# Eight-core attention and token-mixing block: piece stores grouped, projections moved ahead of the first bias rows, and the work of finished sequences put in another order

## The chip, the cores and the metric

One Trainium2 chip. The program runs on 8 cores at once, each with its own four sequences of 256 tokens by 128 channels. The metric is device microseconds of the slowest core, as the median of several executions. A change of under about 2% can't be told from none.

## The reference, cut to what matters

```python
def attention(x):                       # x: 32 x 256 x 128, 16 heads of 8
    q, k, v = heads(x @ w_qkv + b_qkv)
    bias[h, t, s] = relu(rel(t - s) * w1 + b1) @ w2 + b2     # rel = sign * log1p(abs)
    attn = softmax(q @ k.T / sqrt(8) + bias)
    return (attn @ v) @ w_out + b_out

def mixing(x):                          # x_prev: the token before, zero for the first
    xr, xk = mu_r * x + (1 - mu_r) * x_prev, mu_k * x + (1 - mu_k) * x_prev
    return sigmoid(xr @ W_r.T) * (square(relu(xk @ W_k.T)) @ W_v.T)

x = layernorm(x + attention(x))
out = layernorm(x + mixing(x))
```

## The kernel before, in words

Everything is one launch with one instruction list for each engine, written out by hand, and semaphores between them. An engine runs its list in order, so an instruction that waits holds all that stand behind it. The list of an engine is the row of calls at the end of its block (for TensorE from L1152, ScalarE from L582, VectorE from L850, GpSimd from L472, the DMA issues of SyncE from L365).

Start. The position bias depends only on t - s. A table of it is made in one PSUM bank (`bias_table`, `largest`, `shift_table`) and cut into three bf16 pieces (`table_pieces`). Each piece is stored to DRAM (`store_piece(i)`), and shifted windows of it are loaded back into `win` (`load_windows(i, first, last, loaded)`) once that piece has landed. `bias(b, p)` starts the score rows of pair p of sequence b by 16 matmuls with an identity over `win`; the first two pairs need the first windows of all three pieces. Meanwhile `project_qk(b)` makes q and k of sequence b, ScalarE (`high_parts`) and VectorE (`low_parts`) split them into two parts, and for sequences 0 and 1 TensorE spreads the rows by `pick_rows(b, j)` and ScalarE copies them (`copy_rows`). For sequences 2 and 3 the spreading goes through DRAM (`store_parts`, `load_rows`). `project_v(0)` and `project_v(2)` make the values of two sequences each. `keep_clock(bank)` is a matmul over zeros into a free bank, to keep TensorE occupied.

Main stretch. 16 rounds, four for each of the four sequences. A round has two pairs of heads: `bias` twice and `scores(b, j)` on TensorE into two score tiles of two banks each, then `exp(b, 2j)` and `exp(b, 2j+1)` on ScalarE, one on each tile. The bias of a pair waits for the exp that last read its tile. `values(b, j)` multiplies the exponentials of one round by v.

Behind it, for each finished sequence g: `num_copy` (ScalarE), `attention_rows` (transposes on TensorE), `normalise` (VectorE), `transpose_o`, `oT_copy`, `project_o`, `add_residual`, `stats1`, `root(g, 0)` (a pow on GpSimd), `apply1`, `transpose_x1`, `x1T_copy`, then for g in 0 and 1 `difference` (GpSimd) and `mix_tokens` (VectorE), and for all `keys`, `key_squares`, `gates`, `tanh`, `mixed`, `gate`, `stats2`, `root(g, 1)`, `negate2` and `apply2` (ScalarE; for sequence 3 VectorE), and the store. Sequence 3 is done in two halves, (3, 0) and (3, 1). `check_low`, `check_both`, `check_all`, `count` and `judge` look whether any softmax sum left a safe range; then a second, general path would run, which this data doesn't take.

`behind(g, h)` names four banks for a finished sequence: for attention rows and projection, for transposes, for keys and mixed values, for gates. For g of 0 to 2 the gates share bank 6 with the transposes, so `transpose_o(g)` waits until `tanh(g - 1)` has read the gates:

```python
            return bank[5], bank[6], bank[7], bank[6]
...
                elif g != B - 1:
                    pe.wait_ge(th_ready, done(g) - 1)
```

Of the kernel before, what the change touches and what calls it, by code (L numbers as in the profile page):

```python
# [15 lines left out]
B = B_ALL // CORES  # L16
# [32 lines left out]
def program(nc, x_tok, xT_in, first_weights, pick_in, weights, rel_weights, bh_in, out_tok):  # L49
# [6 lines left out]
    with ctx:  # L56
# [101 lines left out]
        def behind(g, h=0):  # L158


            if g == B - 1:
                return (bank[1], bank[3], bank[0], bank[3]) if h == 0 else (bank[2], bank[4], bank[1], bank[4])
            return bank[5], bank[6], bank[7], bank[6]
# [156 lines left out]
        def _(sp):  # L320
# [23 lines left out]
            def store_piece(i):  # L344

                sp.wait_ge(pieces_ready, i + 1)
                sp.dma_start(bass.AP(pieces_dram, i * SHIFTS * NREL, [[P, QUADS], [NREL, SHIFTS], [1, NREL // QUADS]]), pieces[:, i, :]).then_inc(pieces_stored[i], DMA)
# [18 lines left out]
            store_piece(1)  # L366
            load_windows(0, 0, 2, 0)
            store_piece(2)
# [36 lines left out]
        def _(pool):  # L405
# [71 lines left out]
            difference(0)  # L477
            root(0, 1)
            root(1, 0)
            difference(1)  # L480
            root(1, 1)
            root(2, 0)
# [13 lines left out]
        def _(act):  # L496
# [89 lines left out]
            copy_rows(0, 1)  # L586
            exp(0, 0)
            exp(0, 1)
            copy_rows(0, 2)
            high_parts(2)  # L590
# [17 lines left out]
            exp(1, 5)  # L608
            high_parts(3)
            oT_copy(0)  # L610
# [9 lines left out]
            tanh(0)  # L620
            exp(2, 4)
            exp(2, 5)
            oT_copy(1)
            exp(2, 6)
            exp(2, 7)
            apply2(0)
# [7 lines left out]
            tanh(1)  # L634
            exp(3, 4)
            exp(3, 5)
            oT_copy(2)
            exp(3, 6)
            exp(3, 7)
            x1T_copy(2)  # L640
            num_copy(3, 0)
            num_copy(3, 1)
            key_squares(2)
            oT_copy(3, 0)
            tanh(2)
            oT_copy(3, 1)
            apply2(1)
            x1T_copy(3, 0)
# [25 lines left out]
        def _(dve):  # L674
# [184 lines left out]
            out_bias()  # L859
            low_parts(3)  # L860
            normalise(0)
# [4 lines left out]
            normalise(1)  # L866
            gate(0)
            stats2(0)
            add_residual(1)
            stats1(1)  # L870
            negate2(0)
            apply1(1)
            mix_tokens(1)
            normalise(2)
            gate(1)
            stats2(1)
            add_residual(2)
            stats1(2)
            negate2(1)
            apply1(2)  # L880
# [4 lines left out]
            add_residual(3, 1)  # L885
            check_low()
            apply1(3, 0)
            stats1(3, 1)
            check_both()
            apply1(3, 1)  # L890
            check_all()
            gate(2)
            stats2(2)
            gate(3, 0)
            negate2(2)
            judge()
            stats2(3, 0)
            gate(3, 1)
            apply2(3, 0)
            stats2(3, 1)  # L900
# [54 lines left out]
        def _(pe):  # L955
# [129 lines left out]
            def transpose_o(g, h=0):  # L1085
                pe.wait_ge(o_ready, done(g, h))
                if g == 0:

                    pe.wait_ge(rows_ready, SPREAD * NQ)
                elif g != B - 1:  # L1090

                    pe.wait_ge(th_ready, done(g) - 1)
                for u in tiles_of(g, h):
                    m = nc.tensor.transpose(behind(g, h)[1][:, u * P:(u + 1) * P], o_out[g % 2][:, u, :], ident[:])  # L1094
                m.then_inc(oT_ps, 1)

            def project_o(g, h=0):
                pe.wait_ge(oT_ready, done(g, h))
                if g >= B:
                    pe.wait_ge(s1_ready, done(g) - 1)  # L1100
                for u in tiles_of(g, h):
                    m = nc.tensor.matmul(behind(g, h)[0][:, u * C:(u + 1) * C], oT[g % 2][:, u * P:(u + 1) * P], wo, start=True, stop=True)  # L1102
                m.then_inc(y_ps, 1)
# [25 lines left out]
            def gates(g, h=0):  # L1129
                xt, to = x1T[g % 2], behind(g, h)[3]  # L1130
                for u in tiles_of(g, h):
                    if g in MIXED:
                        m = nc.tensor.matmul(to[:, u * C:(u + 1) * C], token_mix[0][:, u * P:(u + 1) * P], wrT, start=True, stop=True)
                        continue
                    nc.tensor.matmul(to[:, u * C:(u + 1) * C], xt[:, 1 + u * P:1 + (u + 1) * P], w_cur[:, 0, :], start=True, stop=False)
                    m = nc.tensor.matmul(to[:, u * C:(u + 1) * C], xt[:, u * P:(u + 1) * P], w_prev[:, 0, :], start=False, stop=True)
                m.then_inc(r_ps, 1)
# [21 lines left out]
            keep_clock(bank[0])  # L1159
            pick_rows(0, 0)  # L1160
            pick_rows(0, 1)
            keep_clock(bank[0])
            bias(0, 0)
            bias(0, 1)
            scores(0, 0)
            project_qk(2)
            project_v(0)
# [32 lines left out]
            project_qk(3)  # L1200
            transpose_o(0)
            values(1, 1)
            bias(1, 6)
# [15 lines left out]
            gates(0)  # L1219
# [4 lines left out]
            mixed(0)  # L1224
            values(2, 1)
            bias(2, 6)
            bias(2, 7)
            scores(2, 3)
            project_o(1)
            values(2, 2)  # L1230
# [11 lines left out]
            gates(1)  # L1242
# [4 lines left out]
            mixed(1)  # L1247
            values(3, 1)
            bias(3, 6)
            bias(3, 7)  # L1250
            scores(3, 3)
            project_o(2)
            values(3, 2)
            transpose_x1(2)
            values(3, 3)
            attention_rows(3, 0)
            attention_rows(3, 1)
            keys(2)
            transpose_o(3, 0)
            gates(2)  # L1260
            project_o(3, 0)
            transpose_o(3, 1)
            project_o(3, 1)
            mixed(2)
            transpose_x1(3, 0)
# [97 lines left out]
```

## Time and profile before

| | |
|---|---|
| median of three executions | 99.49 us (98.47, 99.49, 99.81) |
| the profiled execution | 98.11 us |
| its span on the slowest core (core 4) | 96.3 us; the eight cores lie between 94.9 and 96.3 |
| mean granted TensorE clock | 0.917 on core 4, up to 0.937 on core 3 |
| busy on core 4 | TensorE 78.4 us (81%), ScalarE 55.2 (57%), VectorE 31.8 (33%), GpSimd 18.5 (19%) |
| the 32 exponentials | 31.0 us, 1021 ns each |
| bias matmuls, score matmuls, value matmuls | 19.3, 8.4 and 18.9 us of TensorE |

Times in the profile are from the start of the span of one core. The granted clock is a share of TensorE's full 2.4 GHz; the records of this kernel hold the levels 1.0 (2.4 GHz) and 0.5 (1.2 GHz), and a mean between them is a stretch that has both.

### The profile page before, as it was taken

The numbers are of one execution on the slowest core, as the hardware profiler recorded it, in microseconds if no ns is written. First come the engines' busy times: TensorE is split into PE (matmuls) and PEld (weight loads), VectorE is DVE, ScalarE is ACT, GpSimd is POOL, SyncE is SP. The second block draws the span as 40 slices with busy tenths as digits, with TensorE's granted clock in tenths as the row PEclk, the third lists the DMA queues.
The fourth block names the chain that finished last, engine by engine and source line by source line (L and its number), as shares of the span: only waits on it lengthen the run. The fifth ranks groups of instructions, "written<-read, shape, count | busy, mean of one in ns | idle before, by whom it ended". The sixth has DMA issues, their size and how long they took to land.

```text
span 96.3 us, 2125 instructions; the slowest of 8 cores (94.9 to 96.3 us)
## 1 busy us (share of the span) xinstructions
PE 78.4 (81%) x836; PEld 45.3 (47%) x836; DVE 31.8 (33%) x133; ACT 55.2 (57%) x93; POOL 18.5 (19%) x59
## 2 busy tenths in 40 slices
PE   6999849999999994299999999999999459768000
PEld 3478418635656652144542665544565128446000
DVE  4261600560031000600520606531525614578820
ACT  6833618688658869011609858888866534625300
POOL 5708900000004600000020200222002200122220
PEclk9999999999999999655579999999999999999755
DMA  0783458979194000095840000010000000010120
GB/s 8 142 212 103 121 123 229 213 288 327 28 287 135 6 0 7 6 358 94 256 157 3 7 0 3 7 57 1 0 7 0 0 0 0 0 54 0 60 62 10
DMA packets 6406, 8.12 MB, mean 84 GB/s; under 512 B 984, under 2 KB 5144, under 8 KB 6392
## 3 DMA queue, kind: packets, MB, share of 16 engines
q1 hardware_dynamic: 6392, 7.94, 29.1%
q8 instruction: 8, 0.13, 0.5%
q14 instruction: 6, 0.05, 0.2%
HBM read 5.22 MB, written 2.72 MB: 82 GB/s over the span
## 4 chain that ended last, share of the span: by engine, by line
PE 57%; ACT 12%; DVE 10%; DMA 7%; issue 6%; POOL 3%; POOLq 1%; SPq 0%; DVEq 0%; ACTq 0%
PE score L1040 16%; PE bank L1068 13%; PE score L1053 8%; ACT p_all L534 7%; DMA pieces_dram<-pieces 5%; POOL rstd L470 3%; PE bank L1003 3%; PE bank L1102 3%; DMA win<-pieces_dram 2%; PE bank L1014 2%; PE bank L1081 2%; DVE st L757 2%; PE bank L1094 1%; DVE x L772 1%; ACT L499 1%
## 5 line engine op out<-in xcount | busy, mean ns | idle before, releaser
L534 ACT ACTIVATE p_all<-score 128x1024 f32<-128x1024 f32 x32 | 31.0, 1021 | 18.2 <-PE score L1053 18.1
L1040 PE MATMUL score<-win,three 96*32 96x512 bf16 x256 | 19.3, 409 | 2.1 <-DMA win<-pieces_dram 1.4
L1068 PE MATMUL bank<-p_all,v_aug 128*32 128x256 f32 x256 | 18.9, 416 | 0.0
L470 POOL TENSOR_TENSOR rstd<-var,neghalf 128x2 f32<-128x2 f32 (+1 forms) x10 | 6.4, 637 | 44.4 <-DVE var L766 44.4
L1040 PEld LDWEIGHTS score<-win,three 96*32 96x32 bf16 x256 | 6.4, 102 | 11.3 <-issue 4.1
L1068 PEld LDWEIGHTS bank<-p_all,v_aug 128*32 128x32 f32 x256 | 7.0, 115 | 5.8 <-issue 1.9
L1053 PEld LDWEIGHTS score<-qk_rows 32*128 32x128 f32 x128 | 5.0, 190 | 7.4 <-issue 5.3
L1053 PE MATMUL score<-qk_rows 32*128 32x256 f32 x128 | 8.4, 338 | 0.0
L455 POOL TENSOR_TENSOR xb<-x_all,bo_row 128x256 f32<-128x256 f32 x4 | 2.8, 739 | 17.9 <-DVE bo_row L740 17.9
L714 DVE SCALAR_TENSOR_TENSOR q_parts<-bank,w_first,q_parts 128x256 fp32r<-128x256 f32 x3 | 1.4, 483 | 11.8 <-ACT k_parts L522 11.8
L527 ACT ACTIVATE qk_rows<-bank 128x512 fp32r<-128x512 f32 x8 | 4.7, 601 | 1.1 <-PE bank L1003 1.1
L725 DVE COPY v_aug<-bank 128x128 f32<-128x128 f32 x8 | 1.8, 282 | 10.6 <-PE bank L1014 10.6
L1094 PE MATMUL bank<-ident,o_out 128*128 128x128 f32 x7 | 1.8, 339 | 3.3 <-DVE o_out L750 3.3
L962 PE MATMUL score<-const-float32-0.0 128*128 128x256 f32 x10 | 4.5, 536 | 0.0
L802 DVE SCALAR_TENSOR_TENSOR xT<-xT,w_all,x1T 128x256 f32<-128x256 f32 x4 | 1.8, 480 | 7.4 <-POOL xT L464 7.4
L989 PE MATMUL bank<-xT,w_first 128*128 128x256 f32 x12 | 4.2, 481 | 0.0
L435 POOL MEMSET v_aug<- 128x1024 f32 x4 | 3.6, 956 | 2.4 <-DVE pieces L704 2.4
L786 DVE TENSOR_TENSOR x<-bank,xb 128x256 f32<-128x256 f32 x3 | 1.3, 424 | 8.3 <-PE bank L1102 8.3
L958 PE MATMUL score<-const-float32-0.0 128*128 128x512 f32 (+1 forms) x4 | 2.9, 880 | 0.8 <-PEq L1357 0.8
L772 DVE TENSOR_SCALAR x<-x,mv,rstd 128x128 f32<-128x128 f32 x8 | 2.5, 344 | 3.1 <-POOL rstd L470 3.1
L1003 PE MATMUL bank<-q_parts,pick 32*128 32x256 f32 x16 | 3.2, 306 | 0.1
L809 DVE SCALAR_TENSOR_TENSOR u<-th,bank 128x256 f32<-128x256 f32 x3 | 1.3, 418 | 5.9 <-PE bank L1142 5.9
(139 smaller groups left out, 109.8 us busy)
## 6 DMA issues: line engine op xcount, KB each, us to landing
win<-pieces_dram SPq DMA_DIRECT2D x11, 126.0 KB, 3.7
q_parts_dram<-q_parts SPq DMA_DIRECT2D x2, 512.0 KB, 4.1
k_parts_dram<-k_parts SPq DMA_DIRECT2D x4, 256.0 KB, 4.1
qk_rows<-q_parts_dram SPq DMA_DIRECT2D x2, 512.0 KB, 5.2
qk_rows<-k_parts_dram SPq DMA_DIRECT2D x2, 512.0 KB, 5.8
x_all<-x_tok SPq DMA_DIRECT2D x1, 512.0 KB, 5.8
xT<-xT_in SPq DMA_DIRECT2D x1, 384.0 KB, 5.8
out<-x SPq DMA_DIRECT2D x3, 128.0 KB, 1.8
```

The lines of the kernel that those rows point to most:

```text
L435: pool.memset(v_aug[b][:], 0.0).then_inc(fills_made, 1)
L470: pool.tensor_tensor(rstd[i][g % 2][:, us], var[i][g % 2][:, us], neghalf[:, us], ALU.pow).then_inc(rstd_ready[i], 1)
L527: nc.scalar.activation(qk_rows[b][:, :, j, :].bitcast(FP32R), pick_bank[j % 2][:].rearrange("p (c t) -> p c t", c=2), ACT.Copy).then_inc(r ...
L534: nc.scalar.activation(p_pair(b, p).rearrange("p h a t -> p (h a t)"), score[p % 2][:], ACT.Exp).then_inc(exp_ready, 1)
L772: a = nc.vector.tensor_scalar(to[:, u, :], tile[:, u, :], mv[i][g % 2][:, u, 0:1], rstd[i][g % 2][:, u:u + 1], ALU.subtract, ALU.mult)
L958: nc.tensor.matmul(bank[0][:, 0:columns], zeros[:, 0:P], zeros[:, 0:columns], start=True, stop=True)
L962: nc.tensor.matmul(free[:, 0:T], zeros[:, 0:P], zeros[:, 0:T], start=True, stop=True)
L989: m = nc.tensor.matmul(qk_bank[b][:, c * T:(c + 1) * T], wqkv[:, c * C:(c + 1) * C], xT[:, b, :], start=True, stop=True)
L1003: m = nc.tensor.matmul(pick_bank[j % 2][:, c * T:(c + 1) * T], pick[r:r + QH * DH, c, part, :], parts[c][b][r:r + QH * DH, part, :], start ...
L1040: nc.tensor.matmul(score[e][q * SHIFTS:(q + 1) * SHIFTS, h * NT * T:(h + 1) * NT * T], three[:, :], window(2 * p + h, q), start=True, stop ...
L1053: m = nc.tensor.matmul(score[e][:, (h * NT + a) * T:(h * NT + a + 1) * T], qk_rows[b][r:r + ROWS, 1, j, a * P:(a + 1) * P].bitcast(FP32R), ...
L1068: m = nc.tensor.matmul(value_bank[g * VC:(g + 1) * VC, c * T:(c + 1) * T], v_aug[b][:, a, j * QH + g, :], p_all[b % 2][:, j * QH + g, a, : ...
```

## The change

Five edits, none of which adds or drops work. (1) SyncE stores the third piece directly after the second, ahead of the first window load. (2) TensorE runs `project_qk(2)` and `project_v(0)` ahead of the first bias rows, and not between the first scores and the second round; ScalarE's `high_parts(2)` moves up with them. (3) Around sequence 3's projection: TensorE runs `transpose_o(0)` and `values(1, 1)` ahead of `project_qk(3)`, ScalarE `oT_copy(0)` ahead of `high_parts(3)`, VectorE `normalise(0)` ahead of `low_parts(3)`. (4) The gates of sequences 0 to 2 go to bank 5. Their wait moves from `transpose_o` to `project_o`, `gates` gains a wait for `normalise(g + 1)`, and `gates`, `mixed`, `tanh`, `gate`, `stats2` and `apply2` of finished sequences come later on their engines; GpSimd's list follows. (5) In the last round `values(3, 3)` and the attention rows of sequence 3 run ahead of `transpose_x1(2)`, and the ends of all four lists are put in another order.

```diff
-            return bank[5], bank[6], bank[7], bank[6]
+            return bank[5], bank[6], bank[7], bank[5]
...                                                  SyncE
             store_piece(1)
+            store_piece(2)
             load_windows(0, 0, 2, 0)
-            store_piece(2)
...                                                  GpSimd
             difference(0)
+            root(1, 0)
             root(0, 1)
-            root(1, 0)
             difference(1)
+            root(2, 0)
             root(1, 1)
-            root(2, 0)
...                                                  ScalarE
+            high_parts(2)
             exp(0, 0)
...
+            oT_copy(0)
             high_parts(3)
-            oT_copy(0)
...
             key_squares(0)
-            tanh(0)
...
             oT_copy(1)
+            tanh(0)
             exp(2, 6)
             exp(2, 7)
-            apply2(0)
...
             key_squares(1)
-            tanh(1)
+            apply2(0)
             exp(3, 4)
             exp(3, 5)
             oT_copy(2)
+            tanh(1)
             exp(3, 6)
             exp(3, 7)
-            x1T_copy(2)
             num_copy(3, 0)
             num_copy(3, 1)
+            x1T_copy(2)
+            oT_copy(3, 0)
+            oT_copy(3, 1)
             key_squares(2)
-            oT_copy(3, 0)
             tanh(2)
-            oT_copy(3, 1)
+            x1T_copy(3, 0)
             apply2(1)
-            x1T_copy(3, 0)
...                                                  VectorE
+            normalise(0)
             low_parts(3)
-            normalise(0)
...
             normalise(1)
+            add_residual(1)
+            stats1(1)
             gate(0)
             stats2(0)
-            add_residual(1)
-            stats1(1)
+            apply1(1)
             negate2(0)
-            apply1(1)
             mix_tokens(1)
             normalise(2)
-            gate(1)
-            stats2(1)
             add_residual(2)
             stats1(2)
+            gate(1)
+            apply1(2)
+            stats2(1)
             negate2(1)
-            apply1(2)
             normalise(3, 0)
             normalise(3, 1)
             add_residual(3, 0)
             stats1(3, 0)
             add_residual(3, 1)
+            stats1(3, 1)
             check_low()
             apply1(3, 0)
-            stats1(3, 1)
+            apply1(3, 1)
             check_both()
-            apply1(3, 1)
-            check_all()
             gate(2)
             stats2(2)
+            check_all()
             gate(3, 0)
+            stats2(3, 0)
             negate2(2)
+            gate(3, 1)
+            stats2(3, 1)
             judge()
-            stats2(3, 0)
-            gate(3, 1)
             apply2(3, 0)
-            stats2(3, 1)
             apply2(3, 1)
...                                                  TensorE, in transpose_o, project_o and gates
-                elif g != B - 1:
-                    pe.wait_ge(th_ready, done(g) - 1)
...
+                if g and g != B - 1:
+                    pe.wait_ge(th_ready, done(g) - 1)
...
+                if g < 2:
+                    pe.wait_ge(o_ready, done(g + 1))
...                                                  TensorE
             project_qk(1)
-            keep_clock(bank[0])
+            project_qk(2)
             pick_rows(0, 0)
             pick_rows(0, 1)
+            project_v(0)
             keep_clock(bank[0])
+            keep_clock(bank[1])
             bias(0, 0)
             bias(0, 1)
             scores(0, 0)
-            project_qk(2)
-            project_v(0)
...
-            project_qk(3)
             transpose_o(0)
             values(1, 1)
+            project_qk(3)
...
             keys(0)
-            gates(0)
...
             transpose_o(1)
-            mixed(0)
             values(2, 1)
+            gates(0)
...
             project_o(1)
+            mixed(0)
...                  (the same again for gates(1) and mixed(1), one sequence later)
             values(3, 2)
-            transpose_x1(2)
             values(3, 3)
             attention_rows(3, 0)
             attention_rows(3, 1)
+            transpose_x1(2)
+            transpose_o(3, 0)
+            transpose_o(3, 1)
+            project_o(3, 0)
             keys(2)
-            transpose_o(3, 0)
+            project_o(3, 1)
             gates(2)
-            project_o(3, 0)
-            transpose_o(3, 1)
-            project_o(3, 1)
+            transpose_x1(3, 0)
             mixed(2)
-            transpose_x1(3, 0)
             keys(3, 0)
```

## Rows read from the trace of the kernel before

**Rows 1.** The page, core 4: busy tenths and granted clock in 40 slices of 2.4 us

```profile
PE   6999849999999994299999999999999459768000
...
PEclk9999999999999999655579999999999999999755
```

**Rows 2.** Timeline of core 4 from 0 to 27 us: start, duration, engine, line, operation [idle before]

```profile
8.97 0.52 SPq L347 DMA_DIRECT2D pieces_dram<-pieces  x1
...
11.17 0.70 PE L962 MATMUL score<-const-float32-0.0 128*128 128x256 f32 x2
...
13.30 1.14 PE L1040 MATMUL score<-win,three 96*32 96x512 bf16 x16 [1.43 <-DMA win<-pieces_dram]
```

**Rows 3.** The chain that ended last, core 4, behind the first scores: start, duration, what

```profile
14.88 1.06 PE bank L989 x4
15.95 0.89 PE bank L1014 x8
```

**Rows 4.** Timeline of core 4 from 0 to 27 us, the first three rounds' exponentials

```profile
14.92 1.94 ACT L534 ACTIVATE p_all<-score 128x1024 f32<-128x1024 f32 x2 [2.60 <-PE score L1053]
...
18.95 1.94 ACT L534 ACTIVATE p_all<-score 128x1024 f32<-128x1024 f32 x2
...
22.12 1.94 ACT L534 ACTIVATE p_all<-score 128x1024 f32<-128x1024 f32 x2 [0.74 <-PE score L1053]
```

**Rows 5.** Core 3 by stretches of 1 us; the number ahead of the DMA share is the clock

```profile
15.00:16.00 1.00, 1.00 (x4) 0.82 (x3) 0.00 (x0) 1.00 (x2) 0.00 (x0) 0.50 0.49 178
```

**Rows 6.** Timeline of core 4 from 27 to 56 us: exponentials and VectorE around sequence 3's projection

```profile
36.10 1.94 ACT L534 ACTIVATE p_all<-score 128x1024 f32<-128x1024 f32 x2 [0.93 <-PE score L1053]
...
38.80 0.48 DVE L714 SCALAR_TENSOR_TENSOR q_parts<-bank,w_first,q_parts 128x256 fp32r<-128x256 f32 x1 [8.73 <-ACT k_parts L522]
...
39.97 0.42 DVE L750 TENSOR_TENSOR o_out<-bank,rsum 128x256 f32<-128x256 f32 x1
...
45.48 1.94 ACT L534 ACTIVATE p_all<-score 128x1024 f32<-128x1024 f32 x2 [3.92 <-PE score L1053]
...
50.41 1.94 ACT L534 ACTIVATE p_all<-score 128x1024 f32<-128x1024 f32 x2 [3.00 <-PE score L1053]
...
53.49 1.94 ACT L534 ACTIVATE p_all<-score 128x1024 f32<-128x1024 f32 x2 [0.37 <-PE score L1053]
```

**Rows 7.** Core 4 by stretches of 1 us, where the clock falls

```profile
39.00:40.00 1.00, 0.00 (x0) 0.00 (x0) 0.96 (x4) 0.00 (x0) 0.00 (x0) 0.67 0.00 0
```

**Rows 8.** The chain that ended last, core 4, in the rounds of sequence 2

```profile
55.67 0.44 PE bank L1133 x4
...
57.89 0.45 PE bank L1142 x4
58.34 1.00 PE bank L1068 x16
59.34 0.87 PE score L1040 x16
...
62.28 1.00 PE score L1040 x16
```

**Rows 9.** Timeline of core 4 from 56 to 76 us: the last step of sequence 0

```profile
62.85 0.88 ACT L565 ACTIVATE x<-s,shift,rstd 128x128 f32<-128x128 f32 x2 [0.23 <-DVE shift L826]
```

**Rows 10.** Timeline of core 4 from 74 us to the end

```profile
74.04 1.94 ACT L534 ACTIVATE p_all<-score 128x1024 f32<-128x1024 f32 x2 [0.91 <-PE score L1053]
...
76.19 0.69 POOL L470 TENSOR_TENSOR rstd<-var,neghalf 128x2 f32<-128x2 f32 x1 [1.80 <-DVE var L766]
...
77.94 1.07 PE L1068 MATMUL bank<-p_all,v_aug 128*32 128x256 f32 x16
...
79.99 0.26 DVE L748 RECIPROCAL rsum<-score 128x16 f32<-128x16 f32 x1 [2.47 <-PE score L1081]
...
81.87 0.26 ACT L547 ACTIVATE oT<-score 128x128 f32<-128x128 f32 x1
...
92.39 0.34 DVE L772 TENSOR_SCALAR x<-s,mv,rstd 128x128 f32<-128x128 f32 x1 [0.73 <-POOL rstd L470]
```

More of the change, by code:

```diff
@@ L589, in _ @@
             copy_rows(0, 2)
-            high_parts(2)
             exp(0, 2)
@@ L1241, in _ @@
             keys(1)
-            gates(1)
             bias(3, 4)
@@ L1246, in _ @@
             transpose_o(2)
-            mixed(1)
             values(3, 1)
+            gates(1)
             bias(3, 6)
@@ L1252, in _ @@
             project_o(2)
+            mixed(1)
             values(3, 2)
-            transpose_x1(2)
             values(3, 3)
```

## The prediction

> **What bounds the kernel now.** I read the page's slices first. TensorE is busy in nine tenths or more of nearly every slice from the seventh on, with a hole in the slices that begin at 36 and 38.4 us, and the granted clock falls to half right behind that hole and again at the very end [rows 1]. The fast part of the kernel is thus a loop of TensorE and ScalarE, and the slow parts are the start, that hole with the low clock behind it, and the end.
>
> Then I list the starts of the exponentials, two for each of 16 rounds. They are the beat of the kernel: a pause on the path shows as a longer interval between two of them. On core 4 the first starts at 14.92 and the next rounds at 18.95 and 22.12 [rows 4], later ones at 36.10, 45.48, 50.41 and 53.49 [rows 6], the last at 74.04 [rows 10]. The shortest interval is 3.08 us (50.41 to 53.49), 3.17 with a copy of rows in it (18.95 to 22.12). There the chain goes exp, exp, second bias, scores, exp. Everything above that is TensorE's own work or a stall. The 15 intervals take 59.1 us, the start 14.9, and from 74.04 to the end of the 96.3 us span are 22.3.
>
> **Start.** SyncE stored the third piece only at 8.97, behind a window load that itself waited for the first piece, and the other window loads came behind it [rows 2]. It is free right after the second store, at about 7.6 (two stores from 6.4, 0.6 each), so the third piece and the windows that need it come some 1.4 us earlier: about 11.9 to 12.4 in place of 13.30. But TensorE is now given work for that time. Before, its last keep-clock matmul went out at 11.17 and took 0.43 of the queue, so 1.70 us were empty until the bias rows of 13.30 [rows 2]. `project_qk(2)` and `project_v(0)` fill them: 4 matmuls of 0.22 (0.87) and 8 of 0.11 (0.89, [rows 3]), 1.76 us, and the number of keep-clock matmuls ahead of the bias stays three. TensorE reaches the bias at 13.3 again, and I take 0 for the head. Bounds: 1.0 us less if the queue packs better than I add, 0.5 more if a window is late. The window loads move as a group by 1.4 us and the second round needs its windows 0.9 earlier, so they aren't late.
>
> **First interval.** Behind the first scores the two projections no longer stand. The interval was 4.03 (14.92 to 18.95), with 1.06 and 0.89 of projections in it [rows 3, 4]. Without them the exp chain binds, as in the next interval, 3.17. Gain 0.86. `high_parts(2)` on ScalarE (two of 0.47) goes in front of the first exp, where it waited 2.60 us [rows 4], so it costs nothing. If that cover were gone it would be 0.86. VectorE's `v_heads(0)` and `low_parts(2)`, and behind them the DRAM stores of sequence 2's parts, come about 4 us earlier; they share the DMA engines with window loads whose need lies 1 us or more behind their landing.
>
> **The hole.** The interval from 36.10 to 45.48 is 9.38 us [rows 6]. TensorE ended its scores at 36.1, made `project_qk(3)`, and then waited for `o_out`, which VectorE wrote at 39.97: it stood behind `low_parts(3)` (38.80), and that behind ScalarE's `high_parts(3)`, queued behind two exponentials of 1.02 [rows 6]. The attention rows that `normalise(0)` needs had been in PSUM since 33.8. With `normalise(0)` first, `o_out` is there at about 34.7, before TensorE asks. The new interval is the sum of TensorE's list: `transpose_o(0)` 0.37, `values(1, 1)` 1.00, `project_qk(3)` 1.06, two biases 0.87, scores 0.44, together 3.74, at full clock (values and biases as in [rows 8]; the projection as in [rows 3]). ScalarE needs two exponentials (1.94), `oT_copy(0)` 0.38 and `high_parts(3)` 0.86, which ends at about 3.4 into the interval, just under. `low_parts(3)` then takes VectorE 0.87 and ends as `project_o(0)` lands, so `add_residual(0)` isn't held. Gain 9.38 - 3.74 = 5.64. The rows of sequence 3 reach DRAM 1 us later in that frame and are needed 10 us on.
>
> **The clock.** The fall begins in the stretch from 39 to 40, with TensorE idle (granted 0.67, [rows 7]), and the low level of 1.2 GHz ends within the slice that begins at 48.2 [rows 1]. Without the hole I expect none. The interval behind it, 45.48 to 50.41, is 4.93 [rows 6]; at full clock its work is 2.96 of TensorE's, so the exp chain's 3.08 binds. Gain 1.85. The Trainium skill (TensorE: Matmul & The Clock Gate, section "HAM oscillation") prices a low stretch at half its length; as an estimate by that page the ten low microseconds here cost 5.0, which with the 3.3 us hole is 8.3 where my two terms say 7.5, and the sum would be 0.8 lower. The trace's intervals differ from it because part of the slow matmuls lies under the exponentials.
>
> **Gates and mixed values.** `gates(g)` (0.44) leaves the interval of keys and `mixed(g)` (0.45) leaves the next one, where gates take its place [rows 8]. The interval of keys was 4.07, all TensorE: twice 0.44 less. The next stays. `mixed` lands in the interval of `project_o(g + 1)`, which had slack: its biases took 1.00 in place of 0.87 waiting for an exp [rows 8]. So sequence 0's pair gives -0.44 and +0.32 (between 0 and 0.45). For sequence 1 the plus falls behind the last exponentials, in the tail. `apply2(0)`, 0.88 of ScalarE [rows 9], moves behind `key_squares(1)`, where it ends at 3.84 into an interval whose scores are ready at 3.63, so this interval shrinks by 0.23 and not 0.44; if `apply2(0)` overlapped more, the rest would come too. New waits: `project_o(1)` waits for `tanh(0)`, which ScalarE ends 0.4 us before; behind it would queue `mixed`, `values` and the biases. `gates(0)` waits for `normalise(1)`, long done. VectorE's `gate(0)` and `stats2(0)` (1.9 us) now stand ahead of `apply1(1)`, which ends 4.47 into the interval; TensorE asks for it at 4.43. Cost nothing, but this cover is thin: up to 0.5.
>
> **The tail.** Let 0 be the start of the last exp pair (74.04). Before, values(3, 3) stood behind `transpose_x1(2)` and began at 3.90, and VectorE's first reciprocal for sequence 3 at 5.95 [rows 10]. Now values begin at 2.1 (after `project_o(2)` 0.64, `mixed(1)` 0.45 and a round of values 1.00), and attention rows are ready at 4.0. But VectorE is then the late one: in its list stand `stats1(2)` (until 2.07), `gate(1)` (0.9), `apply1(2)` (0.6), `stats2(1)` (1.0), and `negate2(1)`, which waits for a pow of 0.69 on GpSimd [rows 10]. That gives 5.3 for the reciprocal: 0.65 gained of the 1.8. Next, ScalarE's `oT_copy(3, 0)` stood at 81.87, that is 7.83, behind `key_squares(2)` [rows 10]; without that it runs at 6.25, and `add_residual(3, 0)` starts at 7.1 in place of 8.66, another 0.9. From there VectorE's list is nearly full: the last `apply2` was 9.7 us later (92.39, [rows 10]), and in the new order, with both `stats1` together and the gate of (3, 1) ahead of `judge`, I add up 9.0, 0.7 less. Tail: 2.3 gained, ends 0 and 3.
>
> **Sum.** 0.86 + 5.64 + 1.85 + 0.44 - 0.32 + 0.23 + 2.29 = 11.0 us. Span 96.3 - 11.0 = 85.3. Around the span lie 98.11 - 96.3 = 1.8 us, so a profiled execution takes 87.1. The median of the runs shown is 1.4 above the profiled one (99.49 to 98.11); which core loses clock where differs from run to run, and I keep that difference: **88.5 us**.
>
> **Rivals.** (a) The tail gives nothing. VectorE's new waits eat what the early values give: `negate2(1)` and the pow ahead of `normalise(3, 0)` speak for it, the 1.5 us that `oT_copy(3, 0)` moves up against it. 88.5 + 2.3 = 90.8. Chance 0.14. (b) The low clock comes elsewhere on the slowest core. Core 3 had it from 15 us on [rows 5], behind the pause that now closes, and the tail keeps several pauses of 0.5 to 1 us. One more slow interval costs 1.85: 90.4. Chance 0.10. (c) The head gains what the windows gain, 1.4: 87.1. Chance 0.05. (d) The hole stays, because something else holds `transpose_o(0)`. It waits for `copy_rows(1, 3)` too, which ended at about 35.2, so little speaks for it. 88.5 + 7.5 = 96.0, chance 0.03. (e) Slower. The denser list has no pause long enough, yet the clock falls at the first thin cover and stays low through the rounds, as TensorE at 1.2 GHz becomes the bound of each. Its price is 1.85 a round; from six rounds on it has eaten the 11.0, and nine give 105. Against it: core 4 went through rounds with 3.08 intervals at full clock with the same small pauses [rows 1, 6]. Chance 0.02.
>
> **How the numbers follow.** My forecast has 0.66. The range of 86.3 to 91.2 takes it with the bounds of head and tail, and (a), (b) and (c); it leaves out (d), (e) and the far ends. A run of this kernel can't tell less than 2%, 2.0 us, from no change. Under 97.5 lie all cases but (e) and part of (d): faster 0.96, within 2% 0.02, slower 0.02.
>
> **What would show it.** First exp at about 14.9, second round 3.2 later. No TensorE pause over 1 us from 36 to 42 and a granted clock of 1.0 there. `o_out` of sequence 0 at about 33.7. Last exp pair at about 65.3. The reciprocal of (3, 0) comes on VectorE right behind a wait for GpSimd's pow, and the last `apply2` starts some 16.1 us behind the last exp pair's start, where it was 18.35. The forecast is wrong if the clock drops in the rounds, if exp pairs stay over 4 us apart in more than one place, or if TensorE waits for `tanh` in `project_o`.

## The result and the profile after

The changed kernel takes 90.65 us (median of four, 89.99 to 93.17), the one before beside it 99.65 (98.47 to 101.42). The ratio is 0.912, with a 95% interval of 0.889 to 0.935: faster, inside the range that was forecast, 2.15 us above the forecast itself. In some executions the cores of one die take longer at a lower clock; the ratios here and below leave these out, and none is given where too few were left. The profiled execution took 90.53 us with a span of 88.8 us on core 1.

The page of core 1 (busy tenths and granted clock, 40 slices of 2.2 us) against [rows 1]:

```profile
PE   6999998699999999999999999999999739988000
...
PEclk9999999975999999999999999999999995799995
```

The hole is gone and the stretch behind it is at full clock. In its place the clock falls twice for a short time, in the rounds of sequence 0 and in the tail. Core 0 has neither:

```profile
core 0: 86.6 us, clock 0.988
core 1: 88.8 us, clock 0.951
```

The start, timeline of core 0 (start, duration, engine, line, operation [idle before <- what ended it]); it answers to [rows 3] and [rows 4]:

```profile
6.41 1.75 SPq L347 DMA_DIRECT2D pieces_dram<-pieces  x3
...
6.64 1.91 PE L989 MATMUL bank<-xT,w_first 128*128 128x256 f32 x4
8.35 1.06 PE L962 MATMUL score<-const-float32-0.0 128*128 128x256 f32 x2
9.21 1.15 PE L989 MATMUL score<-xT,w_first 128*128 128x256 f32 x4
...
11.82 1.16 PE L1014 MATMUL bank<-w_first,xT 128*128 128x128 f32 x8
...
12.81 1.03 PE L962 MATMUL score<-const-float32-0.0 128*128 128x256 f32 x4
...
13.78 1.05 PE L1040 MATMUL score<-win,three 96*32 96x512 bf16 x16
...
15.30 1.94 ACT L534 ACTIVATE p_all<-score 128x1024 f32<-128x1024 f32 x2 [1.57 <-PE score L1053]
...
18.47 1.94 ACT L534 ACTIVATE p_all<-score 128x1024 f32<-128x1024 f32 x2 [0.75 <-PE score L1053]
```

All three stores go out together. The bias matmuls at 13.78 no longer wait for a DMA: they follow the keep-clock matmuls directly. The list of TensorE sets the start. The second round comes 3.17 later.

The projections are the rows of L989. The first takes 1.91 here and the second 1.15, where 1.02 is the time at full clock, so TensorE was slow up to about 9.3 us (the granted clock on record says 1.00 all the while). On core 1 it became fast earlier:

```profile
8.35 0.65 PE L962 MATMUL score<-const-float32-0.0 128*128 128x256 f32 x2
8.85 1.02 PE L989 MATMUL score<-xT,w_first 128*128 128x256 f32 x4
```

This start of `project_qk(1)`, 9.21 or 8.85, differs from core to core and from execution to execution; it comes back in the experiments.

Around sequence 3's projection, timeline of core 0, against [rows 6]:

```profile
33.71 0.42 DVE L750 TENSOR_TENSOR o_out<-bank,rsum 128x256 f32<-128x256 f32 x1
...
35.52 0.44 PE L1091 MATMUL bank<-ident,o_out 128*128 128x128 f32 x2
...
35.62 1.94 ACT L534 ACTIVATE p_all<-score 128x1024 f32<-128x1024 f32 x2 [0.93 <-PE score L1053]
...
39.47 1.94 ACT L534 ACTIVATE p_all<-score 128x1024 f32<-128x1024 f32 x2 [0.57 <-PE score L1053]
...
42.55 1.94 ACT L534 ACTIVATE p_all<-score 128x1024 f32<-128x1024 f32 x2 [1.14 <-PE score L1053]
```

`o_out` is written by 34.13, 1.4 us before TensorE asks for it at 35.52. The interval that was 9.38 is now 3.85, and the next one 3.08.

Two rounds of sequence 2, the chain of core 1 (start, duration, what), against [rows 8]:

```profile
49.97 0.37 PE bank L1091 x2
50.34 1.00 PE bank L1068 x16
51.34 0.64 PE bank L1136 x4
51.98 0.98 PE score L1040 x16
```

The gates (L1136, L1133 before) stand behind the values now, and the same four matmuls take 0.64 where [rows 8] had 0.44. The bias behind them takes 0.98 where it took 0.87 behind values.

The tail, timeline of core 0, against [rows 10]:

```profile
66.22 1.94 ACT L534 ACTIVATE p_all<-score 128x1024 f32<-128x1024 f32 x2 [0.87 <-PE score L1053]
...
70.68 0.69 POOL L470 TENSOR_TENSOR rstd<-var,neghalf 128x2 f32<-128x2 f32 x1 [1.61 <-DVE var L766]
...
71.40 0.16 DVE L826 SCALAR_TENSOR_TENSOR shift<-mv,rstd 128x2 f32<-128x2 f32 x1 [0.80 <-POOL rstd L470]
71.48 0.25 DVE L748 RECIPROCAL rsum<-score 128x16 f32<-128x16 f32 x1
...
72.11 0.33 PE L1091 MATMUL score<-ident,o_out 128*128 128x128 f32 x1 [1.40 <-DVE o_out L750]
...
73.33 0.29 DVE L786 TENSOR_TENSOR x<-score,xb 128x128 f32<-128x128 f32 x1 [0.79 <-PE score L1102]
...
82.36 0.34 DVE L772 TENSOR_SCALAR x<-s,mv,rstd 128x128 f32<-128x128 f32 x1 [0.52 <-POOL rstd L470]
```

From the last exp pair to the reciprocal of (3, 0) are 5.26 us (it was 5.95), to `add_residual(3, 0)` 7.11 (8.66), to the last `apply2` 16.14 (18.35). VectorE waits 0.80 for the pow in `negate2(1)`, and TensorE 1.40 for `o_out` behind that. On core 1 the clock falls right behind this pause:

```profile
74.00:75.00 1.00, 1.00 (x5) 0.82 (x5) 0.58 (x2) 0.14 (x1) 0.00 (x0) 0.50 0.00 0
```

(stretch, its length, busy share of TensorE, weight loads, VectorE, ScalarE, GpSimd, then the granted clock.) That core's tail is 21.83 us, an undisturbed one 20.35 to 20.4. Its other low stretch, from 18 to 23, made its second interval 4.40 in place of 3.17.

### The profile page after: what moved, and what is told of

Read it like the earlier page. It is cut to its first block, busy times and chain, and to the rows that moved or that the text cites. A ratio compares the mean times of both kernels' runs of the same rounds, so it can differ in the third digit from the quotient of the medians.

```text
span 88.8 us, 2125 instructions; the slowest of 8 cores (86.5 to 88.8 us)
## 1 busy us (share of the span) xinstructions
PE 77.2 (87%) x836; PEld 45.1 (51%) x836; DVE 31.7 (36%) x133; ACT 55.0 (62%) x93; POOL 18.6 (21%) x59
## 4 chain that ended last, share of the span: by engine, by line
PE 68%; DVE 13%; ACT 10%; issue 3%; POOL 2%; DVEq 0%; ACTq 0%
PE score L1040 16%; PE bank L1068 12%; PE score L1053 8%; ACT p_all L534 6%; PE bank L989 4%; PE score L962 4%; PE bank L1003 3%; DVE st L757 3%; PE bank L1014 2%; PE bank L1102 2%; PE bank L1081 2%; DVE x L772 2%; PE bank L1091 2%; DVE mv L763 2%; POOL rstd L470 2%
## 5 line engine op out<-in xcount | busy, mean ns | idle before, releaser
L1040 PE MATMUL score<-win,three 96*32 96x512 bf16 x256 | 18.5, 397 | 1.4 <-ACT p_all L534 1.3
L1068 PE MATMUL bank<-p_all,v_aug 128*32 128x256 f32 x256 | 17.6, 395 | 0.0
L989 PE MATMUL bank<-xT,w_first 128*128 128x256 f32 x12 | 4.1, 473 | 0.0
L522 ACT ACTIVATE q_parts<-bank,w_first 128x256 fp32r<-128x256 f32 x3 | 1.4, 476 | 3.0 <-PE bank L989 3.0
L989 PEld LDWEIGHTS bank<-xT,w_first 128*128 128x128 f32 x12 | 2.8, 239 | 0.9 <-issue 0.4
L542 ACT ACTIVATE num<-bank 128x512 f32<-128x512 f32 (+1 forms) x5 | 2.5, 517 | 1.2 <-PE bank L1068 1.2
```

What stands on the lines that cost most here:

```text
L989: m = nc.tensor.matmul(qk_bank[b][:, c * T:(c + 1) * T], wqkv[:, c * C:(c + 1) * C], xT[:, b, :], start=True, stop=True)
L1040: nc.tensor.matmul(score[e][q * SHIFTS:(q + 1) * SHIFTS, h * NT * T:(h + 1) * NT * T], three[:, :], window(2 * p + h, q), start=True, stop ...
L1068: m = nc.tensor.matmul(value_bank[g * VC:(g + 1) * VC, c * T:(c + 1) * T], v_aug[b][:, a, j * QH + g, :], p_all[b % 2][:, j * QH + g, a, : ...
```

## The experiments

The starts of the exponentials gave nearly every reading: away from low-clock stretches and from waits for windows, an interval whose lists are the same came out equal within 0.03 us on all cores and in all kernels. "Undisturbed" below is a core with no low clock before the last 8 us. The "tail" is the time from the start of the last exp pair to the end of the span. Cores, intervals and tails are those of the one profiled execution of each kernel. Kernels of one group ran on one chip beside the kernel before; its median there stands with each group.

**Taking the change apart** (kernel before beside them: 101.70 us).

Edit 3 alone, in the kernel before:

```diff
+            oT_copy(0)
             high_parts(3)
-            oT_copy(0)
...
+            normalise(0)
             low_parts(3)
-            normalise(0)
...
-            project_qk(3)
             transpose_o(0)
             values(1, 1)
+            project_qk(3)
```

> The kernel before with edit 3 alone (attention rows of sequence 0 normalised, transposed and copied ahead of sequence 3's projection). My sum holds the hole and the low clock for 7.4 us of the 9.0 measured: the interval of 9.38 becomes 3.85, the one behind it 3.08, the granted clock stays 1.0 from 36 to 50 us, and the median is 92.3. Rival (the hole only closes together with the new places of gates and the VectorE order): one of the next intervals grows by more than 1 us and the median is 95 or more.

Measured: 95.23 us, ratio 0.947 (0.933 to 0.961). Core 4:

```profile
36.12 1.94 ACT L534 ACTIVATE p_all<-score 128x1024 f32<-128x1024 f32 x2 [0.93 <-PE score L1053]
39.96 1.94 ACT L534 ACTIVATE p_all<-score 128x1024 f32<-128x1024 f32 x2 [0.58 <-PE score L1053]
43.04 1.94 ACT L534 ACTIVATE p_all<-score 128x1024 f32<-128x1024 f32 x2 [1.14 <-PE score L1053]
```

The intervals are 3.85 and 3.08 on all eight cores with no low clock from 36 to 50 us, so edit 3 closes the hole by itself. But the gain is not 7.4: the ratio stands for some 5.3 us, and the 92.3 that I expected was missed. Part is given back at the end: the tail, 22.0 to 22.4 on seven cores before, is 23.5 to 23.7 on seven here. TensorE waits there for `transpose_x1(2)` as before, and now the clock falls behind that pause on every core (before, on core 5 alone). Core 4, timeline and one stretch:

```profile
70.22 0.46 PE L1108 MATMUL bank<-ident,x 128*128 128x128 f32 x2 [1.94 <-DVE x L772]
70.61 1.94 PE L1068 MATMUL bank<-p_all,v_aug 128*32 128x256 f32 x16
```

```profile
71.00:72.00 1.00, 1.00 (x16) 0.39 (x8) 0.00 (x0) 0.10 (x1) 0.00 (x0) 0.50 0.00 0
```

The same pause of 1.94 us cost no clock on seven cores of the kernel before. So the length of the pause alone doesn't decide. The two kernels differ only in edit 3, some 30 us earlier; what in the time between decides was not isolated.

Edit 3 alone undone, in the changed kernel (the diff above, reversed).

> The changed kernel with edit 3 alone undone. By my sum the hole and the low clock are back and cost what they cost in the kernel before: an interval of about 9.4 and one of 3.1 to 4.9, median 90.65 + 7.4 = 98.0. Rival (the denser rounds around it carry the clock over the hole): an interval of 9.4, the next one 3.1, no low clock, median 95.5 to 96.

Measured: 98.76 us, but with a wide spread, 94.91 to 101.38. The profiled execution is the one of 94.91, and what follows is read from it; that the median lies near the expected 98.0 says little. The hole costs less than I held: interval 8.67 to 8.78 on all cores and 3.08 behind it, as on six cores of the kernel before. Its low clock lasts until 43 or 44 us and lies inside the long interval. A second long interval (4.93 and 5.16) came only on cores 4 and 6 before, where the clock stayed low until 50 us. All tails were 21.5 to 22.1, with a low stretch from 77 to 82. The hole is thus 4.8 to 4.9 us in place and 1.2 to 1.7 in the tail. In another execution of this kernel one core took 99.5 us where four took 92.4 to 93.0; no trace shows where it lost them.

Edit 5 undone: the lists behind the last exponentials as before.

```diff
             values(3, 2)
+            transpose_x1(2)
             values(3, 3)
             attention_rows(3, 0)
             attention_rows(3, 1)
-            transpose_x1(2)
-            transpose_o(3, 0)
-            transpose_o(3, 1)
-            project_o(3, 0)
             keys(2)
...                  and so on for the rest of TensorE, ScalarE and VectorE
```

> The changed kernel with the lists behind the last exponentials as they were (edit 5 undone: values(3, 3) behind transpose_x1(2), the old order of ScalarE, VectorE and TensorE from there). By my sum 1.9 us more on an undisturbed core (22.3 from the start of the last exp pair to the end, now 20.4), median 92.5. Rival (VectorE's pow wait eats the early values): the same 20.4 and 90.65.

Measured: 92.06 us, ratio 0.916 (0.904 to 0.927). Tails are 22.0 to 22.4 without a low stretch and 22.7 to 22.8 with one; the change had 20.4. The tail gives 1.6 to 2.1 us, 1.9 from median to median as expected here, for 2.3 in the prediction's sum, and rival (a) falls.

Edits 1 and 2 undone.

```diff
             project_qk(1)
+            keep_clock(bank[0])
-            project_qk(2)
             pick_rows(0, 0)
             pick_rows(0, 1)
-            project_v(0)
             keep_clock(bank[0])
-            keep_clock(bank[1])
             bias(0, 0)
             bias(0, 1)
             scores(0, 0)
+            project_qk(2)
+            project_v(0)
...                  with store_piece(2) behind the first window load, high_parts(2) behind copy_rows(0, 2)
```

> The changed kernel with edits 1 and 2 undone (the third piece stored behind the first window load, the two projections between the first scores and the second round). By the traces the first exp comes at 14.9 in place of 15.3 and the first interval is 4.03 in place of 3.17: 0.5 us more on an undisturbed core, and up to 1.5 more where the clock is low from 15 to 18 us, as on five of eight cores of the kernel before. Median 91.1 to 91.8. Rival (the two edits cost as much in the head as they give): 90.65.

Measured: 92.61 us, above the 91.1 to 91.8 that I expected. Undisturbed cores: first exp at 14.8 to 14.9, interval 4.03, spans 86.8 to 87.2. That is what the changed kernel's undisturbed cores take (86.5 to 87.0), so for them the head's edits give little. Four cores have the low clock from 14 to 19 us, a first interval of 4.8 to 5.3, and spans of 89.6 to 90.9. What edits 1 and 2 bring is the clock there. The tail holds a part that I hadn't expected: six of eight cores have a low stretch at 74 to 79 us, two of them (88.7 and 89.3) with no earlier one. I can't say whether the head draws it.

**Edit 1 alone undone** (kernel before: 100.17 us): `store_piece(2)` behind `load_windows(0, 0, 2, 0)`.

> The changed kernel with edit 1 alone undone (the third piece stored behind the first window load). My prediction held that TensorE's list and not the windows sets the first bias rows, so 1.4 us later windows cost nothing or little: first exp at 14.9 to 15.6 as now, median 90.65. Rival (the grouped stores are what lets the projections pay): the first bias waits for the windows, the second round too, and the median is 1 us or more higher.

Measured: 93.92 us. Two undisturbed cores took 87.0 and 87.1, no more than with the grouped stores, as held; a third took 89.0 with its first exp at 17.26, since its first projection waited 0.61 for its input and the next one still ran slow (1.91). But where TensorE came early it waited for windows twice. Core 3, timeline and a stretch:

```profile
13.80 1.16 PE L1040 MATMUL score<-win,three 96*32 96x512 bf16 x16 [0.57 <-DMA win<-pieces_dram]
...
16.98 1.14 PE L1040 MATMUL score<-win,three 96*32 96x512 bf16 x16 [1.12 <-DMA win<-pieces_dram]
```

```profile
24.00:25.00 1.00, 1.00 (x11) 0.55 (x14) 0.00 (x0) 1.00 (x2) 0.00 (x0) 0.50 0.30 104
```

Its clock was low from 18 to 29 us and its span 92.2; core 4 was like it with 91.3. The two waits cost next to nothing in themselves (the first interval was 3.19); two long rounds (5.16 and 5.10) and a low stretch in the tail make most of the 5.2 us that core 3 lost and of core 4's 4.3. Four cores of eight had the clock low in the rounds. The median fits the rival ("1 us or more higher") and not my 90.65, and the executions agree (93.4 to 94.2). That the later windows draw the fall isn't shown, though: a fall of the same length came on two cores with the stores grouped (`negate2(1)` moved, below), the four cores are among the five that had an early start (below, at `project_v(2)`), which comes before this edit acts, and the changed kernel wasn't run on this very chip.

**Placement and waits** (kernel before: 101.74 us).

Gates and `project_qk(3)` directly behind the transposes:

```diff
             transpose_o(1)
+            gates(0)
             values(2, 1)
-            gates(0)
```

(and likewise for `gates(1)`; `project_qk(3)` between `transpose_o(0)` and `values(1, 1)`.)

> The changed kernel with gates(0) and gates(1) directly behind the transposes and ahead of the values, and project_qk(3) likewise directly behind transpose_o(0): the same instructions in another place. Theory: the three intervals that I had too short (3.85 for 3.74, 3.43 for 3.12, 3.33 for 3.08) hold a cost of changing from the values' matmuls of 32 columns to full 128 x 128 ones and back; then they become 3.54 to 3.74, 3.12 and 3.08, and an undisturbed core's span is 0.6 to 0.7 shorter. Rival (gates cost 0.64 wherever they stand, or DMA writes slow them): intervals unchanged.

Measured: 90.97 us, ratio 0.903 (0.882 to 0.923). The three intervals are 3.54, 3.12 and 3.05 on all cores: 0.90 us less. The chain of core 0:

```profile
48.63 0.37 PE bank L1091 x2
49.00 0.45 PE bank L1136 x4
49.45 1.00 PE bank L1068 x16
50.45 0.86 PE score L1040 x16
```

The four gates are back at 0.45 and the bias at 0.86. It was their place. Spans of undisturbed cores are 85.5 to 86.1, where they were 86.5 to 87.0. The median shows nothing of it, since three cores of eight had low stretches and took 87.2 to 87.7.

`negate2(1)` behind `normalise(3, 1)`:

```diff
-            negate2(1)
             normalise(3, 0)
             normalise(3, 1)
+            negate2(1)
```

> The changed kernel with VectorE's negate2(1), which waits for GpSimd's pow, behind normalise(3, 0) and normalise(3, 1). Theory: that pow holds the end. The tail of an undisturbed core goes from 20.4 to 19.5 us, TensorE's pause of 1.40 in it to about 0.5, and with it the low clock at 73 us on some cores goes too: median 88.5. Rival (VectorE's list is full, the wait only moves): tail 20.2 or more, median as before.

Measured: 91.17 us, ratio 0.915 (0.901 to 0.929). The tail is 19.27 to 19.64 on all cores and none has a low clock in it before the last 8 us. Core 0:

```profile
70.37 0.25 DVE L748 RECIPROCAL rsum<-score 128x16 f32<-128x16 f32 x1
...
71.00 0.33 PE L1091 MATMUL score<-ident,o_out 128*128 128x128 f32 x1 [0.42 <-DVE o_out L750]
```

TensorE's pause is 0.42 in place of 1.40. My expected median of 88.5 was missed all the same: two cores had the clock low from 17 to 28 us and took 89.1 and 89.4, with the others at 85.6 to 86.0.

No keep-clock matmuls ahead of the first bias:

```diff
-            keep_clock(bank[0])
-            keep_clock(bank[1])
             bias(0, 0)
```

> The changed kernel without the two keep-clock matmuls ahead of the first bias rows (they write zeros that nothing reads). Theory: TensorE's list and not the windows sets the start; the first exp comes up to 0.9 earlier, 14.4 on most cores, and the clock falls in rounds 1 to 3 no more often than now (two of eight cores). Rival (they hold the clock): the low clock is back at 14 to 19 us on most cores and the slowest core is 1 us later than now.

Measured: 92.32 us, ratio 0.931 (0.898 to 0.965). Both sides had half of it. The first exp comes at 13.9 to 15.1, about 0.7 earlier, but the clock was low in the rounds of sequence 0 on six cores and in the tail on seven, for two and two in the changed kernel. The slowest core took 90.1 us for 88.8. So the keep-clock matmuls seem to save more than the 0.7 they cost; the intervals of the two ratios overlap.

Two keep-clock matmuls in the tail's pause:

```diff
             transpose_x1(2)
+            keep_clock(bank[0])
+            keep_clock(bank[0])
             transpose_o(3, 0)
```

> The changed kernel with two keep-clock matmuls (0.44 us each, over zeros, read by nothing) between transpose_x1(2) and transpose_o(3, 0), where TensorE pauses 1.40 us. Theory: that pause draws the low clock at 73 us; no core has one there, undisturbed tails stay 20.4, and the slowest core ends 1.4 us earlier: median 89.3. Rival (the clock falls whatever is put there, or later in the tail): low stretches as now, 90.65.

Measured: 89.56 us, ratio 0.900 (0.890 to 0.910). Core 0:

```profile
72.73 0.33 PE L1091 MATMUL score<-ident,o_out 128*128 128x128 f32 x1 [0.51 <-DVE o_out L750]
```

The pause is 0.51, no core had a low stretch at 73 us, tails 20.3 to 20.7. Two such cores of eight in the changed kernel would be little to go by. But seven kernels here have this pause at 1.38 to 1.40 on all their cores, and 34 of these 56 cores have a low stretch right behind it; in the three kernels in which it is cut to 0.40 to 0.53 (this one, `negate2(1)` moved, and all together) none of 24 has. The rest is again the fall at 18 us, on three cores.

**Filling the first rounds, and all together** (kernel before: 100.17 us).

`project_v(2)` in the first round's pause:

```diff
             pick_rows(0, 2)
+            project_v(2)
...
-            project_v(2)
             pick_rows(1, 1)
```

> The changed kernel with project_v(2) in the first round's wait for the exponentials (behind pick_rows(0, 2)) and no longer ahead of the fifth. Theory: TensorE's pauses of 0.7 and 0.3 us there draw the low clock that some cores have from 17 us on, and real work of 1.09 us fits in them: the first interval stays 3.17, the fourth goes from 4.05 to 3.2, no core has a low stretch between 17 and 28 us, undisturbed span 0.85 less. Rival (the fall comes from the start, whatever the rounds hold): low stretches as before, and the first interval grows by what the fourth loses.

Measured: 89.11 us, ratio 0.890 (0.881 to 0.900). The first interval stays 3.17 and the fourth falls from 4.05 to 3.08. No core has a low clock between 17 and 28 us. In the profiles of the changed kernel and of its five variants with the same head 12 of 48 cores had one; here and in the next kernel none of 16.

The cores' starts make this stronger. In those 48 cores `project_qk(1)`, long before anything that this edit moves, began before 8.86 us on eleven: all eleven have the fall in the rounds, and of the other 37 one has it. Here and in the next kernel it began that early on four cores, and none of them has it. Without the two keep-clock matmuls three of the five later cores had it too. What makes a core's start early was not looked into.

Undisturbed spans are 85.1 to 85.7. Three cores still have the fall in the tail, behind the pause of 1.39, and two of them are the slowest (87.1 and 87.4).

The three re-orderings together:

> The changed kernel with three re-orderings together: gates and project_qk(3) directly behind the transposes (measured 0.9 on an undisturbed core), negate2(1) behind normalise(3, 1) (measured 0.9), project_v(2) in the first round (0.85 by sum). If they add up: undisturbed spans of 84.0, no low clock before the last 8 us, median 86.5. Rival (the low clock turns up at another place on one core in eight): undisturbed 84.0, slowest core 86 or more, median 88 to 89.

Measured: 86.26 us (85.93 to 87.01, six executions), ratio 0.865 (0.859 to 0.871). The cores lie between 83.2 and 84.6. The page of core 7 and its span:

```profile
PEclk9999999999999999999999999999999999999985
```

```profile
core 7: 84.6 us, clock 0.984
```

Intervals of 3.08, 3.54, 3.12 and 3.05 where they were placed, tails of 19.4 to 19.9, no low clock before the end on any core. This is what I expected (84.0 and 86.5). It beats both kernels, the changed one by 4.4 us in its median (0.865 against 0.912 of the kernel before, not run on one chip). In the profiled executions the slowest core went from 88.8 to 84.6. Of these 4.2 us about 2.8 came off every core (86.7 on an undisturbed one to 83.9 on average), and the rest is low clock that the slowest core no longer has. The first exp still comes at 14.6 to 15.7.

## Why the prediction was right, and where its steps weren't

**The hole** was read right: `low_parts(3)` ahead of `normalise(0)` held TensorE, and with the order turned the interval is 3.85, for 3.74 summed. 0.11 was missing for the bias behind `project_qk(3)`, 0.98 for 0.87.

**The clock.** That the low level comes with the hole and goes with it was right in place. The term of 1.85 was mis-sized as the kernel's: I took it from core 4, the slowest, and six of eight cores had 3.08 there already. Five of those six paid in their first interval (5.3 to 5.6 in place of 4.03), for which I had priced only 0.86, and the sixth in its tail. First interval, hole and the interval behind it together were summed as 8.35 us; against the changed kernel they come to 8.2 on core 4 and 7.2 on core 0. So one kind of core made up for the other in part, which is luck: I had read the intervals of core 4 and not of all eight. Cores 4 and 6 had 10.2 us of low clock there and the others 3.4. They exceeded the others by 1.9 to 2.1 in the second interval and about 0.7 in the first (9.38 against 8.56 to 8.76), 2.5 to 2.8 in all. By the Trainium skill's half of the length (TensorE: Matmul & The Clock Gate, "HAM oscillation") an estimate for these 6.8 us more is 3.4. The rows stay below it; that ScalarE bounds part of each interval would explain this, but no run isolates it.

**The head.** First interval 3.17 as summed. The first exp was to stay at 14.9; it comes at 14.3 to 15.7, on five of eight cores 0.2 to 0.8 later. The step that failed is "TensorE reaches the bias at 13.3 again". On core 1 it does, at 13.30. On core 0 `project_qk(1)` starts at 9.21 for 8.85, behind matmuls that ran slow for longer, and with no DMA wait left to absorb it the bias comes at 13.78. The grouped stores, which I held to give nothing in the head, gave nothing on an undisturbed core; with them undone alone the median was 93.9.

**Gates and mixed values.** 4.07 to 3.63 and 3.08 to 3.40 were summed, 3.64 and 3.39 measured. "The next stays" failed: 3.43 for 3.12, and for the second sequence 3.33 for 3.12. The gates aren't 0.44 in every place; behind values they are 0.64 and make the bias behind them 0.11 dearer. With `apply2(0)` the interval is 3.73, a little under the 3.85 of my sum.

**The tail.** 16.14 to the last `apply2` for 16.1 predicted, the reciprocal right behind the pow, `add_residual(3, 0)` at 7.11 for 7.1. It ends 20.4 behind the last exp pair, where before it was 22.3: 1.9 for 2.3 summed. What is missing lies behind the last `apply2`: 4.24 us from its start to the end of the span on core 0, 3.91 before on core 4, which the sum kept unchanged.

**The sum.** An undisturbed core was to take 85.3 us and takes 86.5 to 87.0, 86.6 on core 0: 0.4 in the head, 0.5 in the intervals (0.6 in three, less 0.1 with `apply2(0)`), 0.4 in the end. The rest is rival (b). I gave it 0.10; the slowest core of the profiled execution has two low stretches, worth 1.23 and 1.45 us, and came out 2.2 above core 0. That makes 3.5 us, and the miss is only 2.15, because the 1.4 that I added for the median over the profiled execution wasn't there: 90.65 against 90.53. I had put it down to which core loses clock in which execution, so it stood in for rival (b) without being priced as such, and that the forecast came this near is in part its luck. If one core in four shows a fall, independently, one of eight shows it in nine executions of ten (an estimate from the 12 of 48); it belonged in the forecast, not among the rivals.

## What to carry to other kernels

When the slowest of eight cores is the metric, read the interval pattern on all cores and price a low clock by how often any core shows it. Closing one pause of TensorE moves all that follow, and a fall of the clock may then come at one that was harmless before; fill the pauses that are left, first with real work from a stage where TensorE is the bound, then with empty matmuls. In an engine's list put the step that waits for a slow helper behind work that is ready.

## What the runs showed of the hardware that was not expected

- Four fp32 matmuls of 128 x 128 take 0.64 us directly behind matmuls of 32 columns and 0.45 behind transposes; 16 bias matmuls of 32 columns take 0.98 behind full-width fp32 ones and 0.86 behind values. Moving three groups was worth 0.90 us of three intervals.
- A pause of 1.94 us of TensorE cost no clock on seven cores of one kernel. In another, which differed only some 30 us earlier, the clock fell behind it on the same seven, and their tails were about 1.2 us longer.
- Waits of 0.57 and 1.12 us in the first rounds stood ahead of a low clock from 18 to 29 us on one core (span 92.2), while another with waits of 0.88 and 0.84 at the same two places kept the full clock (span 87.0). What tells these two apart wasn't settled. Over six kernels with the same head the fall went with an early start of TensorE's full speed: eleven of the eleven cores whose `project_qk(1)` began before 8.86 us, one of the 37 others. With real work in the first round's pause none of four such early cores had it.
- Two empty matmuls of 0.44 us cut the tail's pause from 1.39 to 0.51 us and no core of eight lost clock behind it; with the pause at its full length 34 of 56 did, over seven kernels.
